# Gelu's table first, decay by tanh, kernel tables and masks dealt out one by one, lag products between two output blocks

## The edit

ScalarE issues the pole inputs last of its loads, runs one small Gelu before anything else, and computes its two sines after the fourth `cond_hi`. The exponential of the decay, before a polynomial in `kernel_exp`, becomes a tanh on ScalarE and five operations on VectorE (`kernel_decays`); the rest of that function is `kernel_poles`. VectorE's work on masks, weights, rates, squares and doublings is put in other places, and `kernel_lags` and the last block of the third group change places on TensorE. The warming products start before the session bias's and are 28 in place of 16 and 4.

```diff
@@ -68,7 +68,7 @@
     UNITS = NQ * HQ
     EARLY = 22
     NM = NG // 2
-    WARM = 16
+    WARM = 28
     KLEN = T + P
     NI, NJ = 16, 32
     NL = NJ + 2 * NI
@@ -182,6 +182,7 @@
         k_half = ph[0:NI, C // 2:C, :].rearrange("p h l -> p (h l)").bitcast(F16).rearrange(
             "p (two h j) -> p h two j", two=2, j=NJ)
         warm = c0_hi[:, 1, 0, :]
+        tiny = sb("tiny", [1, 1])
         zeros = sb("zeros", [C, 2, P], F16)
 
 
@@ -559,13 +560,13 @@
 
         @block.scalar
         def _(act):
-            act.dma_start(kz[:, 0:NST], bass.AP(tensor=log_a_re.tensor, offset=0, ap=[[0, 2], [NST, C], [1, NST]])).then_inc(s_kin, 16)
-            act.dma_start(kz[:, NST:NST + 1], bass.AP(tensor=log_dt.tensor, offset=0, ap=[[0, 2], [1, C], [1, 1]])).then_inc(s_kin, 16)
             act.dma_start(sid_e[:, :], sess_row.broadcast_to([NS, B])).then_inc(s_bs, 16)
             act.dma_start(bs_sb[:, :], b_sess).then_inc(s_bs, 16)
             act.dma_start(b2_col[:, :], bass.AP(tensor=b2.tensor, offset=0, ap=[[0, BPG], [1, C], [1, 1]])).then_inc(s_b2, 16)
             for i in range(2):
                 act.dma_start(w2_sb[HID * i:HID * (i + 1), :], w2).then_inc(s_w2, 16)
+            act.dma_start(kz[:, 0:NST], bass.AP(tensor=log_a_re.tensor, offset=0, ap=[[0, 2], [NST, C], [1, NST]])).then_inc(s_kin, 16)
+            act.dma_start(kz[:, NST:NST + 1], bass.AP(tensor=log_dt.tensor, offset=0, ap=[[0, 2], [1, C], [1, 1]])).then_inc(s_kin, 16)
 
             def gelu(m, r):
 
@@ -607,13 +608,19 @@
                     nc.scalar.copy(k_half[:, CH * half:CH * (half + 1), 0, :],
                                    bank[half][0:NI, :].rearrange("p (h j) -> p h j", j=NJ)).then_inc(s_khi, 1)
 
+            def kernel_turns():
+
+                act.wait_ge(s_ka, 1)
+                nc.scalar.activation(ex, kre, ACT.Tanh, scale=0.5)
+                nc.scalar.activation(ksin[:, 0, :], ks[:, 5, 0:NST], ACT.Sin)
+                nc.scalar.activation(ksin[:, 1, :], ks[:, 5, 0:NST], ACT.Sin, scale=0.5).then_inc(s_kb, 1)
+
+            act.wait_ge(s_wz, 1)
+            nc.scalar.activation(tiny[:, :], warm[0:1, 0:1], ACT.Gelu)
             act.wait_ge(s_cm, 1)
             for n in range(2):
                 act.wait_ge(s_wg[n], 16)
                 nc.scalar.activation(w_raw[:, n, :], w_raw[:, n, :], ACT.Copy, scale=cmask[:, n:n + 1]).then_inc(s_wa, 1)
-            act.wait_ge(s_ka, 1)
-            nc.scalar.activation(ksin[:, 0, :], ks[:, 5, 0:NST], ACT.Sin)
-            nc.scalar.activation(ksin[:, 1, :], ks[:, 5, 0:NST], ACT.Sin, scale=0.5).then_inc(s_kb, 1)
             act.wait_ge(s_b2, 16)
             act.wait_ge(s_bh, 1)
             for m in range(2):
@@ -630,15 +637,22 @@
                 gelu(2, r)
             for n in range(2, 4):
                 cond_hi(n)
+            kernel_turns()
             for g in range(NT - 1):
                 m = 2 * g + 2
-                spread(g)
-                for j in range(2):
-                    cond_hi(2 * m + j)
                 if g == 2:
+                    for j in range(2):
+                        cond_hi(2 * m + j)
+                    spread(g)
                     kernel_hi()
-                gelu(m + 1, 0)
-                turned_hi(g)
+                    turned_hi(g)
+                    gelu(m + 1, 0)
+                else:
+                    spread(g)
+                    for j in range(2):
+                        cond_hi(2 * m + j)
+                    gelu(m + 1, 0)
+                    turned_hi(g)
                 for r in range(1, 4):
                     gelu(m + 1, r)
                 for i in range(KC - 1):
@@ -706,7 +720,7 @@
 
             N1 = NST + 1
 
-            def kernel_phases():
+            def kernel_rates():
                 dve.wait_ge(s_kin, 48)
                 exp_small(ks[:, 2, 0:N1], ksc[:, 0:N1], kz[:, :], ks[:, 0, 0:N1], ks[:, 1, 0:N1])
                 link(V.scalar_tensor_tensor(ke[:, :], ks[:, 2, 0:N1], 1.0, ksc[:, 0:N1].bitcast(F32), ALU.add, ALU.mult))
@@ -718,6 +732,8 @@
                 link(V.tensor_scalar(kre, ke[:, 0:NST], dt, stride_re[:, 0:1], ALU.mult, ALU.mult))
                 link(V.tensor_scalar(kim, kai[:, :], dt, stride_im[:, 0:1], ALU.mult, ALU.mult))
 
+            def kernel_phases():
+
                 link(V.tensor_scalar(ks[:, 4, 0:NST], kim, 1.0 / (4 * HALF_PI), ROUND, ALU.mult, ALU.add))
                 link(V.tensor_scalar(ks[:, 4, 0:NST], ks[:, 4, 0:NST], ROUND, None, ALU.subtract))
                 src = kim
@@ -726,23 +742,23 @@
                     src = ks[:, 5, 0:NST]
                 V.tensor_scalar(ks[:, 5, 0:NST], src, -PI_BELOW, PI_BELOW, ALU.max, ALU.min).then_inc(s_ka, 1)
 
-            def kernel_exp():
-
-                link(V.tensor_scalar(kz[:, 0:NST], kre, -87.0, None, ALU.max))
-                exp_small(ks[:, 2, 0:NST], ksc[:, 0:NST], kz[:, 0:NST], ks[:, 0, 0:NST], ks[:, 1, 0:NST])
-                scale = ksc[:, 0:NST].bitcast(F32)
-                link(V.tensor_scalar(ks[:, 3, 0:NST], scale, 1.0, None, ALU.subtract))
-                link(V.tensor_tensor(em1, ks[:, 2, 0:NST], scale, ALU.mult))
-                link(V.tensor_tensor(em1, em1, ks[:, 3, 0:NST], ALU.add))
-                link(V.scalar_tensor_tensor(ex, ks[:, 2, 0:NST], 1.0, scale, ALU.add, ALU.mult))
-                V.tensor_scalar(exm2, ex, -2.0, None, ALU.mult)
+            def kernel_poles():
 
                 link(V.tensor_scalar(ar, ke[:, 0:NST], -1.0, None, ALU.mult))
                 link(V.tensor_tensor(inv, ar, ar, ALU.mult))
                 link(V.tensor_tensor(t1, ai, ai, ALU.mult))
                 link(V.tensor_tensor(inv, inv, t1, ALU.add))
                 link(V.tensor_scalar(inv, inv, 0.5, None, ALU.mult))
-                V.reciprocal(inv, inv).then_inc(s_ke, 1)
+                link(V.reciprocal(inv, inv))
+
+            def kernel_decays():
+
+                dve.wait_ge(s_kb, 1)
+                link(V.tensor_scalar(exm2, ex, -1.0, 1.0, ALU.mult, ALU.add))
+                link(V.reciprocal(exm2, exm2))
+                link(V.scalar_tensor_tensor(em1, ex, 2.0, exm2, ALU.mult, ALU.mult))
+                link(V.tensor_scalar(ex, em1, 1.0, None, ALU.add))
+                V.tensor_scalar(exm2, ex, -2.0, None, ALU.mult).then_inc(s_ke, 1)
 
             def weights(n):
 
@@ -893,12 +909,6 @@
                     last = V.tensor_scalar(orow_sb[:, a, :], perm_sb[:, :], float(T * a), None, ALU.add)
                 last.then_inc(s_yrow, 1)
 
-            kernel_phases()
-            dve.wait_ge(s_bm, 1)
-            V.tensor_copy(bias_h[:, :], bank[4][:, 0:B // 2]).then_inc(s_bh, 1)
-            dve.wait_ge(s_cm, 1)
-            for n in range(2, 4):
-                weights(n)
             dve.wait_ge(s_seq, 16)
             link(V.tensor_tensor(seq_part[:, :, :], seq_sb[:, :].rearrange("p (n b) -> p n b", b=BPG),
                                  quad_hot[:, :].unsqueeze(1).broadcast_to([P, NG, BPG]), ALU.mult))
@@ -906,8 +916,15 @@
             dve.wait_ge(s_z0, 1)
             for n in range(4):
                 steps_mask(n)
+            dve.wait_ge(s_bm, 1)
+            V.tensor_copy(bias_h[:, :], bank[4][:, 0:B // 2]).then_inc(s_bh, 1)
+            dve.wait_ge(s_cm, 1)
+            for n in range(2, 4):
+                weights(n)
+            kernel_rates()
             for n in range(4, 6):
                 weights(n)
+            kernel_phases()
             dve.wait_ge(s_b2, 16)
             cond_masked(0)
             cond_masked(1)
@@ -925,7 +942,7 @@
                 weights(n)
             for n in range(4, 8):
                 steps_mask(n)
-            kernel_exp()
+            kernel_poles()
             dve.wait_ge(s_wh, 3)
             V.tensor_tensor(b_lo[:, :], b_t, b_hi[:, :], ALU.subtract).then_inc(s_wl, 1)
             dve.wait_ge(s_bb, 16)
@@ -934,43 +951,56 @@
                 route_first(g)
                 for j in range(2):
                     cond_masked(2 * m + j)
+                if g == 0:
+                    kernel_decays()
+                if g == 2:
+                    kernel_upper()
                 route_second(g)
                 for j in range(2):
                     cond_lo(2 * m + j)
+                route_weights(g)
+                if g == 1:
+                    doubled(1)
+                    square(2)
                 if g == 2:
                     kernel_lo()
-                route_weights(g)
                 turned_lo(g)
                 if g == 1:
-                    doubled(3)
+                    doubled(2)
                 result(g, 0)
+                if g == 2:
+                    result(g, 1)
+                    result(g, 2)
                 for j in range(2):
                     cond_masked(2 * (m + 1) + j)
-                result(g, 1)
-                result(g, 2)
+                if g < 2:
+                    result(g, 1)
+                    result(g, 2)
+                if g < NT - 2:
```

(64 more changed lines are left out.)

## The program it belongs to

```python
h = gelu(einsum('bct,bch->bht', x * cmask, W[sess]) + b[sess])
c0 = (einsum('bht,hs->bst', h, W2) + b2) * tmask
rw, sel = top_k(c0 @ W_router.T, 2)
w = softmax(rw) scattered to 8 experts
x = x + c0 @ W_base.T + b_base + lora(c0, w) * 2
# layer 1: the convolution kernel
dt = exp(log_dt); A = -exp(log_A_real) + 1j * A_imag; dtA = A * dt
Cs = Cc * (exp(dtA) - 1) / A
K = 2 * einsum('hn,hnl->hl', Cs, exp(dtA * arange(512))).real
y = (irfft(rfft(x * mask) * rfft(K)) + x * mask * D) * mask
x = x + unperm(einsum('bhm,hmd->bhd', gelu(einsum('bhd,hdm->bhm', perm(y), up)), down))
```

## Where the time went without the edit

| what | value |
|---|---|
| time, median of 3 runs | 208.6 us (206.89 to 208.82) |
| time of the profiled execution, its span | 205.2 us, 203.3 us |
| granted TensorE clock, mean | 0.955 of full speed |
| busy TensorE / VectorE / ScalarE / GpSimd | 165.8 / 129.5 / 80.4 / 72.2 us |
| chain that ended last | TensorE 62%, VectorE 16%, ScalarE 9%, issue 5% of the span |

### One profiled run, no edit

The page is one execution under the profiler, slowest core; times in us unless marked ns, Lnnn a source line. Parts: engine busy times, 40 slices in busy tenths (PEclk is TensorE's granted clock), DMA queues, the critical chain, the costliest instruction groups (busy, mean ns, idle before and its releaser), DMA issues.

```text
span 203.3 us, 4157 instructions
## 1 busy us (share of the span) xinstructions
PE 165.8 (82%) x1633; PEld 86.4 (43%) x1644; DVE 129.5 (64%) x346; ACT 80.4 (40%) x117; POOL 72.2 (35%) x96
## 2 busy tenths in 40 slices
PE   0785977199999399988999999699999968989820
PEld 0221362144564143653544745399975642121100
DVE  4782788981669978799446473344474648888610
ACT  0379760025424035450353301400015517999900
POOL 5777700560431000620002600600677762473330
PEclk9997599759999999999999999999999999999995
DMA  3699998000005600055029999995699999278370
GB/s 63 194 289 303 361 370 212 2 2 3 0 9 200 208 2 3 0 206 210 6 33 308 349 347 349 357 342 209 203 235 400 410 407 393 75 218 354 117 285 14
DMA packets 31891, 40.90 MB, mean 201 GB/s; under 512 B 6368, under 2 KB 23808, under 8 KB 31872
## 3 DMA queue, kind: packets, MB, share of 16 engines
q1 hardware_dynamic: 27320, 27.49, 41.8%
q0 software_dynamic: 4096, 13.11, 17.8%
q10 hardware_dynamic: 456, 0.04, 0.2%
HBM read 27.96 MB, written 12.66 MB: 200 GB/s over the span
## 4 chain that ended last, share of the span: by engine, by line
PE 62%; DVE 16%; ACT 9%; issue 5%; ACTq 2%; DMA 1%; POOL 0%; DVEq 0%
PE duo L1114 17%; PE duo L1226 12%; PE duo L1247 6%; ACT hid L664 5%; PE duo L1123 5%; PE duo L1076 4%; PE duo L1067 3%; PE duo L1055 3%; PE duo L1165 3%; PE duo L1258 3%; ACT hid L575 2%; DVE tmask L754 2%; DVE c_t L761 1%; DMA bs_sb<-in_b_sess 1%; PE duo L1091 1%
## 5 line engine op out<-in xcount | busy, mean ns | idle before, releaser
L1114 PE MATMUL duo<-c_hi,wb 128*128 128x512 f16 x128 | 42.8, 390 | 0.5
L664 ACT ACTIVATE hid<-duo 128x1024 f32<-128x1024 f32 x32 | 31.0, 1021 | 30.1 <-PE duo L1247 29.1
L513 POOL TENSOR_TENSOR u_lo<-u,u_hi 128x512 bf16<-128x512 f32 x15 | 17.3, 1168 | 69.0 <-ACT u_hi L601 69.0
L575 ACT ACTIVATE hid<-duo,bias_h 128x512 f32<-128x512 f32 x32 | 19.6, 693 | 13.3 <-PE duo L1055 13.3
L1114 PE MATMUL duo<-c_lo,wb 128*128 128x512 bf16 x54 | 21.2, 393 | 0.0
L1114 PEld LDWEIGHTS duo<-c_hi,wb 128*128 128x128 f16 (+1 forms) x128 | 12.9, 101 | 16.6 <-issue 4.2
L601 ACT CAST u_hi<-u 128x512 f16<-128x512 f32 x16 | 9.9, 618 | 23.8 <-DVE u L880 23.6
L1076 PE MATMUL duo<-ident,c_t 128*128 128x128 f32 x64 | 10.7, 314 | 10.3 <-DVE c_t L761 10.3
L880 DVE SCALAR_TENSOR_TENSOR u<-duo,bb_col,u 128x512 f32<-128x512 f32 x16 | 11.5, 746 | 10.6 <-PE duo L1123 10.5
L467 POOL DMA_INDIRECT w_raw<-in_w_sess,row_w x16 | 15.8, 989 | 6.1 <-issue 4.6
L1258 PE MATMUL duo<-hid,down_sb 128*32 128x512 f32 x128 | 17.0, 605 | 1.0 <-ACT hid L664 1.0
(11 more groups left out here) (192 smaller groups left out, 306.9 us busy)
## 6 DMA issues: line engine op xcount, KB each, us to landing
x_sb<-in_x SPq DMA_DIRECT2D x16, 256.0 KB, 5.0
u<-in_x_steps SPq DMA_DIRECT2D x4, 1024.0 KB, 8.3
x_rows<-u SPq DMA_DIRECT2D x8, 512.0 KB, 5.5
x_sb<-k_rev SPq DMA_DIRECT2D x16, 256.0 KB, 6.5
toep<-k_rev SPq DMA_DIRECT2D x8, 256.0 KB, 4.8
y_rows<-c_hi SPq DMA_DIRECT2D x4, 512.0 KB, 5.7
toep<-in_w_base_t SPq DMA_DIRECT2D x1, 1024.0 KB, 7.5
ph<-k_rev SPq DMA_DIRECT2D x4, 256.0 KB, 5.9
```

The source lines that it names most:

```text
L513: nc.gpsimd.tensor_tensor(u_lo[:, i, :, b], u[:, g % 2, i], u_hi[:, i, :, b], ALU.subtract).then_inc(s_ul, 1)
L575: nc.scalar.activation(hid0[:, (4 * m + r) % 8, :], cond_banks(m)[r][:, :], ACT.Gelu, bias=bias_h[:, 4 * m + r:4 * m + r + 1]).then_inc(s_ ...
L664: nc.scalar.activation(hid1[:, 2 * v % 8:2 * v % 8 + 2, :], ps_u(v)[:, :, :], ACT.Gelu).then_inc(s_ug, 1)
L1114: mm(acc[:, :], w[:, k, P * i:P * (i + 1)], c[:, g % 2, k, :], start=(k == 0 and w is wb_hi and c is c0_hi), stop=False, skip_group_check= ...
```

## On the chip

The edit saved 3.7% of the run time.

| | before | after |
|---|---|---|
| time, median | 207.75 us (203.19 to 208.82, 4 runs) | 196.13 us (195.73 to 197.40, 4 runs) |
| profiled execution, its span | 205.2 us, 203.3 us | 197.4 us, 195.6 us |
| granted clock, mean of the profiled execution | 0.955 | 0.967 |

The ratio is 0.963, with a 95% interval of 0.954 to 0.973. It compares fast runs alone, while the median before also holds slow ones, so the quotient of the two medians, 0.944, is lower.

A forecast was written before the change was run, and what follows sets the result against it. The prediction took a chain passed between TensorE and VectorE through the loop's three groups to set the time. Gains of 4.3 + 4 + 1.5, about 10 us, took 208.6 to 198.6 us, range 195 to 204.

The forecast's parts named there:

- Group one: Before the loop's first group: 4.1 us of exponential dropped, 1.7 us of clock regained, 1.5 us new waiting; net about 4.3 us.
- Groups two and three: Tables and masks spread over later gaps: the 3.15 us wait vanishes, the last two waits largely too; about 4 us.
- the last two of the four waits: TensorE's waits for masked blocks besides those of 5.64 and 3.15 us: 1.5 us together, predicted to go largely.
- Start: Before the loop: Gelu's 1.28 us table load leaves the first activation's path, pole rates precede the first masked block; 1.5 us gained.
- Lag products: Later lag products on TensorE: their new place moves work without adding any; counted as nothing.
- The rival: TensorE waits for routed weights and convolution tables, the clock falls, waits return elsewhere: 210 us; slower was given 0.04.

## Review

### Why the prediction was right, and where its terms were off

The main cause of the gain is less idle time of TensorE at the openings of the first two of the loop's three groups, where it had waited for masked blocks that VectorE's in-order stream brought late, and the end of the low clock that had followed the longer of these waits. Group one's wait fell from 5.64 to 1.74 us and group two's from 3.15 us to none, in a span that went from 203.3 to 195.6 us. Each of the two was undone alone: with the polynomial exponential put back, the kernel took 200.86 us instead of 196.13; with tables and masks put back in one run after group one, 201.24 us. The same waits, 5.64 and 3.13 us, returned in the traces.

The parts lean on each other. Undone one at a time, the exponential, the tables and masks, and the third group's order cost 4.7, 5.1 and 5.7 us, 15.5 together, twice the 7.7 us between the two spans; so none of these figures is a share of the gain.

- *Group one: 4.1 us less on VectorE, 1.7 us of clock given back, 1.5 us of new waiting, 4.3 us net.* Right. The wait fell by 3.90 us. The stretch behind it ran at a granted clock of 1.00 (2.4 GHz) instead of 0.50 (1.2 GHz), which gave 2.28 us (6.18 us before; 4.77 after, less its new wait of 0.87). The five decay operations ahead of the second routing step cost waits of 0.87 and 0.44 us, which were gone when the polynomial was put back. Together about 4.9 us; with the polynomial put back the kernel was 4.7 us slower.
- *Groups two and three: 4 us from dealing the tables and masks out, of it up to 1.5 us from the last two of the four waits.* Right in the main, a little large. The 3.15 us wait went. The 1.5 us were misread: only 0.54 us of them lay behind it, at group three, and went; the other 0.96 us lay at the start, ahead of all groups, and became 3.62. The stage from group two to group three gained only 0.25 us: masks now stand ahead of the last result, and the second block of that stretch waited 1.35 us for a Gelu that ScalarE ran after that result. With the masks put back behind it that wait was 0.29 us.
- *Start: 1.5 us.* This term failed. The first transposes came at 20.13 us, against 19.97 before. Gelu's table load did leave the path, and with the warming products that stood ahead of it gone too, the second product of the first block ran 2 us earlier (15.42 against 17.43 us). But VectorE's stream now begins with the masks, and their lengths were queued behind four x tiles and landed only at 10.45 us, a wait of 6.01 us; all the pole rates came after it. With the lengths loaded first the first transposes started at 17.32 us and the kernel took 194.80 us, 1.3 us less, about what the term had promised. The step had moved the pole rates behind the masks and not asked when the masks' own input would land.
- *Lag products: no cost, no gain.* The sum of their stage agrees (36.93 to 36.65 us), the reason does not. With the third group's order put back alone, on all engines, the kernel took 201.79 us: the last doubling, now at the end of group two, and the upper powers (`kernel_upper`) then stood there together, the transposes waited 2.05 us, and the clock behind fell to 0.69. So the dealing out needs the new order, which lets VectorE do the upper powers after group three's first masked blocks. What the lag products' place alone is worth no run shows.
- *Tail.* Not in the sum: from the convolution to the end 71.40 us became 72.15. In the trace after, the gathered input of the second head landed at 144.78 us and VectorE waited 1.78 us for it. With the lengths loaded first that stage took 71.28 us, and 71.49 to 72.80 in the three other runs, so this may be variation of the transfers; it stays open.
- *The rival, waits returning in new places at 210 us.* New waits did come, 0.87, 0.44 and 1.35 us, but the clock did not fall behind them: the granted clock was 1.00 from 41.40 to 100.00 us. The convolution's first product waited for no table; its wait, 1.50 us for ScalarE, is the same before and after.

The sum of about 10 us was larger than what was gained: a ratio of 0.963, and 7.7 us between the two spans. That the predicted 198.6 us lies close to the measured 196.13 is in part luck: it was counted down from 208.6 us, while the traced run before took 205.2 us and the fastest 203.19. Counted down from 205.2 us, 10 us less would have been 195.2, below every run of the changed kernel.

### What to carry to other kernels

When one engine's in-order stream feeds the one that bounds the kernel, ask of every piece of side work what stands behind it in that stream: some 4 us of an exponential ahead of a group's first block cost 4.7 us here, while the upper powers, done after group three's first masked blocks, left no wait of transposes behind them. A piece that is dealt into a gap fills it, so the gap's former work must be moved too, and what is moved to the front brings its own inputs' landing times with it. A wait of the matmul engine can have two prices, its own length and the clock behind it.

### What the runs showed of the hardware that was not expected

The lower clock does not follow a wait's length alone. Behind 5.64 us the granted clock was 0.50 over the next 5.05 us in the kernel before and 0.57 over 6.27 us with the polynomial put back. Behind 2.05 us, with the third group's order put back, it was 0.69 over the next 10.89 us; behind 3.13 us, with tables and masks put back, 0.71 over 5.04 us. But behind the 3.15 us at group two in the kernel before, the stage from 70.65 to 85.30 us had 1.00:

```profile
70.65:85.30 14.65, 14.54 (x96) 7.03 (x99) 11.45 (x29) 6.93 (x13) 3.19 (x3) 1.00 0.01 5
```

Small VectorE operations took three to five times as long while GpSimd subtracted. After, VectorE and then GpSimd:

```profile
50.52 0.25 DVE L766 TENSOR_SCALAR w_raw<-w_raw,cmask 128x64 f32<-128x64 f32 x1
50.67 1.30 DVE L770 TENSOR_SCALAR tmask<-t_row,seq_col 128x512 f16<-128x512 f16 x1
52.01 1.03 DVE L766 TENSOR_SCALAR w_raw<-w_raw,cmask 128x64 f32<-128x64 f32 x1
52.95 0.34 DVE L770 TENSOR_SCALAR tmask<-t_row,seq_col 128x512 f16<-128x512 f16 x1
...
57.45 1.16 DVE L851 TENSOR_TENSOR tables<-tables 128x64 f32<-128x64 f32 x1
```

```profile
50.67 2.31 POOL L514 TENSOR_TENSOR u_lo<-u,u_hi 128x512 bf16<-128x512 f32 x2 [1.10 <-ACT u_hi L602]
57.37 1.16 POOL L514 TENSOR_TENSOR u_lo<-u,u_hi 128x512 bf16<-128x512 f32 x1 [4.39 <-ACT u_hi L602]
```

A mask of 0.34 us took 1.30 and a weight of 0.25 us took 1.03, each ending within 0.2 us of one of GpSimd's two subtractions. In the kernel before, a weight had met a subtraction so (1.03 us at 60.86 us), but the eight masks from 59 to 90 us had not (0.34 or 0.35 us each); dealing masks forward moved a mask onto a subtraction in two places (50.67 and 75.08 us). The Trainium skill ("SBUF — State Buffer", section "SBUF: two separate sides") calls the port pair that the two engines share an exclusive lock that one holds for a whole instruction while the other fully blocks; on VectorE's side it names two kinds of operations, those in a 2-port mode and, against a GpSimd operation that reads SBUF, those with two inputs in SBUF. The trace agrees with blocking (1.30 us for 0.34); it does not show of which kind each operation was, and no run took the subtractions away.
